# An adaptive-norm transformer block: the stage ahead of attention, put in another order

**Profile.** The page is one execution under the profiler, slowest core; times in us unless marked ns, Lnnn a source line. Parts: engine busy times, 40 slices in busy tenths (PEclk is TensorE's granted clock), DMA queues, the critical chain, the costliest instruction groups (busy, mean ns, idle before and its releaser), DMA issues.

```text
span 780.7 us, 9870 instructions; the slowest of 8 cores (756.6 to 780.7 us)
## 1 busy us (share of the span) xinstructions
PE 618.1 (79%) x3788; PEld 402.3 (52%) x3788; DVE 470.9 (60%) x928; ACT 303.9 (39%) x549; POOL 295.1 (38%) x167
## 2 busy tenths in 40 slices
PE   1765949579729655399898987679999989998997
PEld 1654838468617433245343443234544445776876
DVE  5892686655626635167778679337777563356533
ACT  1425554536400010155454453235655543335220
POOL 1751353123531132064554445216565735361000
PEclk9986998978978977599797898859999999998999
DMA  8995357561464544403032050040300041550001
GB/s 245 329 303 190 81 160 245 190 214 66 153 147 109 129 97 81 135 1 83 1 85 52 2 136 1 2 81 1 83 2 2 32 137 64 199 183 11 27 28 55
DMA packets 57746, 80.84 MB, mean 104 GB/s; under 512 B 41249, under 2 KB 41505, under 8 KB 53090
## 3 DMA queue, kind: packets, MB, share of 16 engines
q1 hardware_dynamic: 57698, 80.20, 35.5%
HBM read 69.56 MB, written 10.49 MB: 103 GB/s over the span
## 4 chain that ended last, share of the span: by engine, by line
PE 49%; DMA 18%; DVE 15%; POOL 6%; ACT 5%; SPq 3%; issue 3%; DVEq 0%; POOLq 0%
PE ps L1452 11%; PE ps L1466 9%; PE ps L1429 8%; PE ps L1601 7%; DMA pair<-in_wmodT 7%; DVE pair L1020 6%; PE ps L1477 4%; DMA wq_full<-in_wq 3%; DMA qst<-shift_row 3%; PE ps L1386 2%; ACT x L841 2%; PE ps L1398 2%; PE ps L1501 2%; DMA stage_g<-in_wT 2%; DMA q_scratch<-qhl 2%
## 5 line engine op out<-in xcount | busy, mean ns | idle before, releaser
L945 ACT ACTIVATE probs<-ps 128x512 f32<-128x512 f32 (+1 forms) x320 | 160.6, 533 | 190.9 <-PE ps L1455 98.9
L798 POOL TENSOR_TENSOR probs<-probs,probs 128x1920 f32<-128x1920 f32 (+3 forms) x64 | 153.9, 2411 | 159.5 <-ACT probs L945 139.4
L1147 DVE TENSOR_REDUCE maxp<-ps 128x1 f32<-128x512 f32 x192 | 127.7, 683 | 91.3 <-PE ps L1429 90.4
L1452 PE MATMUL ps<-qst,kst 98*128 98x512 f32 (+1 forms) x320 | 138.1, 441 | 30.5 <-DMA qst<-shift_row 29.6
L1429 PE MATMUL ps<-kst,qst 96*128 96x512 f32 (+2 forms) x320 | 131.9, 430 | 37.8 <-DVE maxp L1147 16.1
L1452 PEld LDWEIGHTS ps<-qst,kst 98*128 98x128 f32 x320 | 64.8, 204 | 107.3 <-issue 47.1
L1429 PEld LDWEIGHTS ps<-kst,qst 96*128 96x128 f32 x320 | 67.7, 214 | 48.2 <-DVE maxp L1147 18.2
L1466 PE MATMUL ps<-probs,v 128*32 128x512 f32 (+15 forms) x1024 | 91.6, 432 | 0.3 <-ACT probs L945 0.2
L1020 DVE SCALAR_TENSOR_TENSOR pair<-pair,silu_row 128x1024 f32<-128x1024 f32 x48 | 83.0, 1752 | 12.4 <-DMA pair<-in_wmodT 12.3
L1150 DVE CUSTOM_DVE_ANT_0 ps<-ps,mask_f 128x128 f32<-128x128 f32 (+3 forms) x128 | 62.4, 495 | 42.8 <-PE ps L1429 42.2
L1386 PE MATMUL ps<-hT,wk 128*128 128x512 f32 x192 | 59.8, 448 | 26.3 <-DVE xcos L1076 17.2
(11 more groups left out here) (120 smaller groups left out, 695.1 us busy)
## 6 DMA issues: line engine op xcount, KB each, us to landing
pair<-in_wmodT SPq DMA_DIRECT2D x24, 1024.0 KB, 10.6
x<-in_x SPq DMA_DIRECT2D x16, 512.0 KB, 13.1
kst<-k_scratch SPq DMA_DIRECT2D x24, 256.0 KB, 6.9
qst<-q_scratch SPq DMA_DIRECT2D x24, 256.0 KB, 4.9
wq_full<-in_wq SPq DMA_DIRECT2D x8, 512.0 KB, 7.7
k_scratch<-qhl SPq DMA_DIRECT2D x8, 512.0 KB, 3.9
q_scratch<-qhl SPq DMA_DIRECT2D x32, 128.0 KB, 2.8
stage_g<-in_wo SPq DMA_DIRECT2D x8, 512.0 KB, 3.4
```

Source lines behind the costliest of these rows:

```text
L798: nc.gpsimd.tensor_tensor(both, both, probs[second % PB][:, 2 * j + 1:NT, :, :], ALU.add).then_inc(pair_added, 1)
L945: nc.scalar.activation(probs[tile % PB][:, u0:u1, :, :].rearrange("p u h r -> p (u h r)"), s_exp[exp_buf(n)][:, 0:(u1 - u0) * P], ACT.Exp, ...
L1147: nc.vector.tensor_reduce(found, rows_in, AX.X, ALU.max).then_inc(max_taken, 1)
L1452: ins = nc.tensor.matmul(s_exp[exp_buf(n)][:, 0:(u1 - u0) * P], kst[i][0:3 * D + 2, k * P:(k + 1) * P], qst[i][0:3 * D + 2, u0:u1, :], sta ...
```

**Old kernel.**

| | us |
|---|---|
| median of 3 runs | 775.13 |
| the profiled execution | 782.5 |
| its span, slowest core | 780.7 |
| spans of the 8 cores | 756.6 to 780.7 |
| PE / DVE / ACT / POOL busy in the span | 618.1 / 470.9 / 303.9 / 295.1 |
| granted TensorE clock, mean of the slowest core | 0.884 |
| the same from 225 to 307 us (query stage) | 0.78 |
| the same from 307 to 325 us (up to the first exponentials) | 0.57 |

**Computes.**

```python
mod = (_silu(c) @ wmod).reshape(2, 6, 1, -1)          # c 2x1024, wmod 1024x6144
sa, ca, ga, sb, cb, gb = (mod[:, i] for i in range(6)) # ga, gb: kept at 0.25 or more in size
h = _layernorm(x) * (1 + ca) + sa                      # x 2x2048x1024
x = x + ga * attention(h, Wq, Wk, Wv, Wo)              # causal, rope, 32 heads, 8 kv heads of 32
h = _layernorm(x) * (1 + cb) + sb
x = x + gb * ffn(h, W, b, A, B, gate_w, gate_b)        # linear + the chosen low-rank branch
```

**Change tried.** Silu rows stay in two PSUM banks and are read from there by the modulation blocks; the four value accumulators of a chunk share two banks, each cleared by a product of zeros first. Values go ahead of keys in the first block of a chunk. GpSimd makes all low parts of the normed rows. The query weights get eight homes instead of four buffers. The last 8 modulation blocks move from attention to query blocks 1 to 3, and the gates' store from group 4 to group 0. Early maxima start at piece 28 of 64 instead of 20, behind a wait for all modulation, and the first shift is turned at piece 56. The last two query stores come behind the first shift's DMA.

```diff
-WQ_BUFS = 4
+WQ_AT = (128, 136, 56, 64, 96, 104, 112, 120)
-OWN_TURNS = (0, 0, 0, 1, 1, 1, 2, 3)
+OWN_TURNS = (0, 0, 0, 0, 0, 1, 2, 3)
+OWN_LAST = [KB - 2, KB - 1]
-LATE_AT = {(ch, k): n for ch in (1, 2, 3) for k, n in zip(range(3, KB), (1, 2, 2, 2, 1))}
+LATE_AT = {(ch, k): n for ch in (1, 2, 3) for k, n in zip(range(1, KB - 1), (1, 1, 2, 2, 1, 1))}
+LATE_OWN = {1: 2, 2: 3, 3: 3}
+OWN_BANKS = (2, 3, 0, 1, 0, 1, 2, 3)
-EARLY_FIRST = 20
+EARLY_FIRST = 28
+TURN_PIECE = 56
-LATE_STEP = [NS + 5, NS + 15, NS + 25, NS + 35, 2 * NS + 8, 2 * NS + 18, 3 * NS + 8, 3 * NS + 18]
-GATE_STEP = LATE_STEP[-1] + 5
+GATE_STEP = 10
...
-        acc = ps[:, 0:6, :]
+        acc = ps[:, 0:4, :]
+        silu_rows = ps[:, 4:6, :]
...
 SyncE:
                 def load_wq(m):
                     if m < 2:
                         sp.wait_ge(mod_done, LEAD)
-                    elif m < WQ_BUFS:
+                    elif m < KVB + 2:
                         sp.wait_ge(tp_done, TURN_NO[NKV - 1, KB - 1] + 1)
                     else:
-                        sp.wait_ge(acc_done, KV_UNITS + m - WQ_BUFS + 1)
+                        sp.wait_ge(acc_done, KV_UNITS)
...
+                load_rope(OWN)
+                load_wq(4)
+                load_pair(LEAD + LATE_EARLY)
+                load_pair(LEAD + LATE_EARLY + 1)
                 for m in range(KVB):
+                    store(NKV - 1, m)
+                load_pair(LEAD + LATE_EARLY + 2)
+                load_wq(5)
+                load_pair(LEAD + LATE_EARLY + 3)
...
                 load_k(0)
-                for m in range(QB):
-                    if m and m + 3 < QB:
-                        load_wq(m + 3)
+                store(OWN, 0)
+                load_q(0)
+                load_wq(6)
+                store(OWN, 1)
+                load_wq(7)
+                store(OWN, 2)
+                sp.wait_ge(mod_done, NPAIR)
+                load_q(1)
+                load_k(1)
+                for m in range(3, QB - 2):
                     store(OWN, m)
...
                 for g in range(HKV):
                     shift_rows(g)
-                    if g in (2, 3):
-                        load_pair(LEAD + LATE_EARLY + g)
-                    if g == GATE_GROUP:
+                    if g == 0:
+                        for m in range(QB - 2, QB):
+                            store(OWN, m)
+                        load_q(2)
+                        load_k(2)
+                        sp.wait_ge(scores_ready, GATE_STEP)
                         sp.wait_ge(mod_final, 3)
...
 VectorE, query stage:
                     if m and k == 1:
                         rotate(OWN, m - 1)
+                        for _ in range(LATE_OWN.get(m, 0)):
+                            mod_late()
+                        if m == max(LATE_OWN):
+                            finish_mod()
...
 TensorE:
+                    if k == 0 and a % 2 == 0:
+                        nc.tensor.matmul(acc[:, KVB + a // 2, :], zeros_b[:, 0:P], zeros_b[:, :], start=True, stop=False)
...
                     rows_ready(ch, k)
-                    keys_part(ch, 0, k)
                     if k:
-                        keys_part(ch, 1, k)
+                        for m in range(KVB):
+                            keys_part(ch, m, k)
                     for a in range(TT):
                         values_part(ch, a, k)
                     if k == 0:
-                        keys_part(ch, 1, k)
+                        for m in range(KVB):
+                            keys_part(ch, m, k)
                 for piece, (m, k) in enumerate(Q_PIECES):
+                    if piece < len(OWN_LAST):
+                        turn(OWN, OWN_LAST[piece])
                     query_part(m, k)
                     if piece == EARLY_FIRST:
-                        pe.wait_ge(v_free, NT)
+                        pe.wait_ge(mod_done, NPAIR)
                         pe.wait_ge(h_hi, len(TURNS))
-                        pe.wait_ge(mask_done, 1)
                     for r in early_at(piece):
                         use_ring(r)
-                pe.wait_ge(rot_free, NROT)
+                pe.wait_ge(rot_free, NROT - 2)
```

More of the change, by code:

```diff
@@ L42 @@
 LATE_EARLY = 12
+MOD_LATE = LATE - LATE_EARLY
 NPAIR = LEAD + LATE
@@ L82, in turns_at @@
     return out
-TURNS = [(0, 0), (0, 1)] + [turn for slot in SLOTS for turn in turns_at(*slot)]
+TURNS = [(0, 0), (0, 1)] + [turn for slot in SLOTS for turn in turns_at(*slot)] + [(OWN, k) for k in OWN_LAST]
 TURN_NO = {turn: s for s, turn in enumerate(TURNS)}
[L89 to L96, removed]
 def part_of(k):
@@ L104, in rot_no @@
     return ch * KVB + m
-LATE_AT = {(ch, k): n for ch in (1, 2, 3) for k, n in zip(range(3, KB), (1, 2, 2, 2, 1))}
+LATE_AT = {(ch, k): n for ch in (1, 2, 3) for k, n in zip(range(1, KB - 1), (1, 1, 2, 2, 1, 1))}
+LATE_OWN = {1: 2, 2: 3, 3: 3}
+assert sum(LATE_AT.values()) == 2 * LATE_EARLY and sum(LATE_OWN.values()) == 2 * MOD_LATE
+OWN_BANKS = (2, 3, 0, 1, 0, 1, 2, 3)
 UNITS_PER_STEP = CH // P
@@ L163, with early_piece @@
 Q_PIECES = [(m, k) for m in range(QB) for k in range(KB)]
-EARLY_FIRST = 20
+EARLY_FIRST = 28
+TURN_PIECE = 56
+def early_piece(i):
+    turn = next(j for j, r in enumerate(EARLY) if RING[r][3] is None)
+    if i < turn:
+        return EARLY_FIRST + i * (TURN_PIECE - EARLY_FIRST) // turn
+    return TURN_PIECE + (i - turn) * (len(Q_PIECES) - TURN_PIECE) // (len(EARLY) - turn)
 def early_at(piece):
-    n = len(Q_PIECES) - EARLY_FIRST
-    j = piece - EARLY_FIRST
-    return EARLY[len(EARLY) * j // n:len(EARLY) * (j + 1) // n] if j >= 0 else []
+    return [r for i, r in enumerate(EARLY) if early_piece(i) == piece]
 RING_AT = {s: [r for r, use in enumerate(RING) if use[0] == s] for s in range(ALL_STEPS)}
@@ L286, in program @@
         wv_full = at(112 + 8, "wv_full", [P, KB, KV])
[L287 to L290, removed]
+        wq = [at(a, f"wq{i}", [P, 2, KB, P], F32R) for i, a in enumerate(WQ_AT)]
+        wq_full = [at(a + 4, f"wq_full{i}", [P, KB, P]) for i, a in enumerate(WQ_AT)]
+        pair = [at(a, f"pair{i}", [P, 2, C]) for i, a in enumerate((48, 72, 128, 136, 80, 88, 16, 24))]
         diag = at(16, "diag", [P, KB, P])
@@ L328, in program @@
         ones = small("ones", [P, P])
+        zeros_b = small("zeros_b", [1, CH], BF16)
         c_t = small("c_t", [P, KB])
@@ L372, in program @@
         kv_in = [sem(f"kv_in{p}") for p in range(len(KV_PARTS))]
-        wq_in = [sem(f"wq_in{b}") for b in range(WQ_BUFS)]
+        wq_in = [sem(f"wq_in{b}") for b in range(QB)]
         whi_done = sem("whi_done")
@@ L595, in _ @@
                 load_pair(7)
-                load_rope(0)
-                sp.dma_start(mask_f[:, :], io["mask"]).then_inc(mask_in, 16)
                 load_pair(LEAD)
                 load_pair(LEAD + 1)
+                load_rope(0)
                 load_x(2, range(TT))
+                sp.dma_start(mask_f[:, :], io["mask"]).then_inc(mask_in, 16)
                 load_wq(0)
                 load_wq(1)
-                for m in range(KVB):
-                    store(0, m)
-                load_rope(1)
@@ L606, in _ @@
[L606 to L618, removed]
+                for ch in range(1, NKV):
+                    for m in range(KVB):
+                        store(ch - 1, m)
+                    load_rope(ch)
+                    load_pair(LEAD + 4 * ch - 2)
+                    load_pair(LEAD + 4 * ch - 1)
+                    if ch < NKV - 1:
+                        load_pair(LEAD + 4 * ch)
+                        load_x(ch + 2, range(TT))
+                        load_pair(LEAD + 4 * ch + 1)
+                    else:
+                        load_wq(2)
+                        load_wq(3)
@@ L753, in _ @@
                     lows(turns_at(ch, k))
-                    if k == (5 if ch == 0 else 2):
+                    if k == (3 if ch == 0 else 2):
                         root(ch + 1)
[L756 to L763, removed]
+                    if ch == 1 and k in (5, 6):
+                        weight_low(KV_SPLITS + k - 5)
+                lows((OWN, k) for k in OWN_LAST)
+                weight_low(KV_SPLITS + 2)
+                low_rot(rot_no(NKV - 1, 0))
+                low_rot(rot_no(NKV - 1, 1))
+                weight_low(KV_SPLITS + 3)
+                pool.wait_ge(mod_done, LEAD + LATE_EARLY)
+                pool.wait_ge(wlo_done, KV_SPLITS + 4)
+                nc.gpsimd.memset(f32(kst[0][3 * D:3 * D + 2, :]), 1.0).then_inc(ones_done, 1)
+                pool.wait_ge(ones_done, 1)
+                for m in range(QB - 1):
+                    low_rot(rot_no(OWN, m))
+                    if m + 4 < QB:
+                        weight_low(KV_SPLITS + m + 4)
+                    if m == 4:
                         pool.wait_ge(acc_done, KV_UNITS)
-                        pool.wait_ge(mod_done, LEAD + LATE_EARLY)
-                        pool.wait_ge(wlo_done, KV_SPLITS + WQ_BUFS)
-                        for i in range(NST):
```

(84 more changed lines are left out.)

103 lines of the change are left out of this document (47 added, 56 removed).

**Predicted.** The prediction took a serial loop of weight loads, buffers and stores to set the pace between key/value products and first exponential; 28 + 6 + 8 + 5 = 47 us saved gave 728 us, 8 times in 10 between 700 and 755.

**Effect.** Run time went down by 15.3%.

The kernel after takes 657.71 us, the median of its runs, beside 775.68 us for the kernel before; the ratio is 0.8466, with a 95% interval of 0.836 to 0.8572. That is 118 us less, where 47 were forecast.

A forecast was written before the change was run, and what follows sets the result against it.

The forecast's parts named there:

- Chunks, forecast 5 us net: Key and value products: values ahead of keys saves waits for rotations, GpSimd's low parts cost something back; 5 us net.
- the new order of keys and values: In the chunks, values ahead of keys cover part of the 17.2 us that key products waited for rotations.
- the low parts' move to GpSimd: GpSimd takes over all low parts, which costs something back; within the 5 us net.
- 6 us for the blocks: In attention, eight modulation blocks leave VectorE; about 6 us saved.
- 8 for the gates' store: Store moves to the first group, removing a 17.0 us shift-row wait beside it; perhaps 8 us for the slowest core.
- TensorE fills most of that time anyway: In attention, TensorE is busy most of the time the eight blocks take on VectorE, so only about 6 us saved.
- The wait of 17.0 us for a shift row: One of two waits making 29.6 us, placed beside the gates' store; moving that store saves perhaps 8 us.
- Query stage, forecast 25 to 30 us: Between key/value products and first exponential, own weight homes start six loads early and break the serial loop; 25 to 30 us.
- should hide part of the last gap: End of the query stage: the shift's transfer, moved among the query products, hides part of the last gap; no separate size.
- The rival for a slower end: Query stage: wait for late modulation and queued loads holds TensorE about 40 us, eats the recovered 36; about 785 us; slower 0.07.

**Why the prediction was wrong: direction right, gain less than half of the measured one.**

The forecast was 728 us, between 700 and 755; measured were 657.7. No single part carries the 118 us. The main cause is that TensorE stood waiting behind VectorE's work, both in the chunks and in attention, and behind a chain of DMA issues in between. The pieces that were measured, each by undoing it or trying it alone: 32 us for the late modulation and the gates out of attention (for 8 us more in the query stage), 21 us for the eight weight homes, 15 us for the silu rows in PSUM, 9 us for the low parts on GpSimd, and 7 us more when these last two and the order of keys, values and late blocks are undone together.

- **The clock, forecast nothing.** The forecast had no term for TensorE's granted clock, though the figures of before showed 0.78 in the query stage. With fewer waits the clock rose from 0.875 to 0.955 in the chunks, from 0.770 to 0.870 in the query stage and from 0.920 to 0.985 in attention, and nearly the same products kept TensorE busy for 7.6, 8.1 and 19.0 us less: 35 us of the 124 that these stages lost.
- **Chunks, forecast 5 us net, measured 48: the step that failed worst.** The forecast priced the new order of keys and values, and took the low parts' move to GpSimd as a cost. It was the other way round. With the old order alone put back the first query product moved by 1.1 us; with 15 of the 40 low parts back on VectorE it came 9.2 us later. The silu rows in PSUM had no term at all. With the rows copied to SBUF again the first query product came 15.3 us later, and the kernel took 667.0 us. The trace of before told it: the 40 blocks in its chunks have a mean of 1624 ns, while the shortest of all 48 took 1206 ns (slowest core, 0 to 205 us).

```profile
L1020 DVE SCALAR_TENSOR_TENSOR pair<-pair,silu_row 128x1024 f32<-128x1024 f32 x40 | 63.8, 1624 | 12.4 <-DMA pair<-in_wmodT 12.3
```

A mean a third above the shortest, with one shape alone, is a block that is held by something. It was held by GpSimd's tensor operations: with the row in SBUF, blocks that began while one ran took 1854 ns on average, and all others at most 1227. With the row in PSUM the longest of 48 is 1223 ns on a core where the SBUF source gave 3348. How much of the 15.3 us came through VectorE's longer blocks and how much through GpSimd's longer operations is not separated.
- The Trainium skill, "SBUF — State Buffer", section "Who interferes with whom", states that a VectorE instruction with two inputs in SBUF contends with a GpSimd instruction that reads SBUF, and one with at most one such input, outside the two-port modes, does not. The trace agrees on both sides: with the row in SBUF the blocks reach 3348 ns and GpSimd's low parts take 1584 ns on average; with the row in PSUM they stay under 1224 and take 1314.
- **Attention, forecast 6 us for the blocks and 8 for the gates' store, measured 37.** The step that failed was "TensorE fills most of that time anyway". By busy time that was so, 313.1 of 336.4 us, and the busy time misled: it was itself stretched, at a granted clock of 0.920, and fell to 294.1 us at 0.985. What stalled TensorE is that the maxima pass through a ring of three banks that VectorE must empty, and eight blocks of 2.4 us in VectorE's queue hold it up. With blocks, gate arithmetic and store put back into attention, and the silu rows in SBUF, it took 333.6 us instead of the 301.2 with the rows in SBUF alone: 16.5 us more idle time of TensorE and 14.7 us more busy time. Without them the median group after the first takes 36.0 us, and TensorE of core 0 was busy without a break from 276 to 456 us.
- **The wait of 17.0 us for a shift row was put in the wrong place.** The forecast set it beside the gates' store in group 4. It is the wait ahead of the first group, on every core; the one at the gates was 12.6 us, on the slowest core alone. The 8 us forecast for the gates' store came from the wrong wait, so it is luck that the group with the store put back was 6.5 us longer. A list of waits sums over the span; split by window it shows two.
- **Query stage, forecast 25 to 30 us, measured 39.** The mechanism was right: buffers, loads and stores in one loop. Eight homes alone in the kernel before gave 20.8 us. The term that was too small is that the early shift "should hide part of the last gap": that gap is the wait of 17 us ahead of the first group, and it vanished whole.
- The rival for a slower end, TensorE held some 40 us in the query stage by the wait for all modulation, came about on a small scale. On every core TensorE stood 16.1 to 19.1 us ahead of the first maxima, until the first queries had landed, and the last modulation block ended 1.8 to 3.0 us before that. With the eight blocks, their loads and that wait moved out, TensorE stood there 8.1 to 11.2 us, and the stage was 8 us shorter.
- **Open:** some 15 us of the chunks. In the kernel before, transposes waited 17.7 us for ScalarE's normed rows, after 2.9 us, and 4.6 us with the rows in SBUF, the 15 low parts on VectorE and the old order all put back; so the norm in two halves and the earlier loads are likely, but neither was tried alone. The early turn of the first shift, about 17 us, is read from the traces and was not run alone.

**What to carry to other kernels.**

Where one form of instruction has a mean far above its shortest, ask what holds it before pricing the work around it; moving one operand to another memory may be worth more than moving the work. An in-order engine that feeds a short ring may have no free time, even at two thirds busy as VectorE was here (227 of 336 us of attention): side work belongs where nobody waits for that engine, and its price is read from a stretch without it (36.0 us a group) rather than from the busy share. A busy TensorE need not be one at full speed: read its busy time together with the granted clock of the stretch. And a wait summed over the span is to be split by window before it is tied to a cause.

**What the runs showed of the hardware.**

- A VectorE block of 128x1024 with one input in SBUF and one in PSUM took 1196 to 1223 ns in all 48 cases, 25 of which began while GpSimd ran a tensor operation; with both in SBUF the same block took 1207 to 3348 ns. There the 21 blocks that began while GpSimd ran none stayed under 1228 ns, even where one began later, and GpSimd's low parts became a fifth longer (1314 to 1584 ns on average).
- The Trainium skill, "VectorE: DVE Perf Modes", section "Rules for kernel authors", advises for elementwise work on a matmul's output either to read PSUM at the plain rate or to copy it to SBUF first where many operations follow. Here 48 operations follow, and the copy costs: the medians are 1217 and 1223 ns, and with the copy the chunks are 15.3 us longer (168.4 beside 153.1). The measurement decides.
- The granted clock fell after TensorE had waited, so a wait cost more than its own length: nearly the same products of attention took 313.1 us of busy time before, at 0.920, and 294.1 after, at 0.985. In attention of the kernel before, core 0 waited 2.9 us for maxima between 402 and 420 us; in the 18 us after that TensorE was busy throughout, at a mean granted clock of 0.69, and 93 products are recorded. In the kernel after, 36 us without a wait, at 1.00 (2.4 GHz), hold 292. First the two stretches of before, then the one of after.

```profile
402.00:420.00 18.00, 15.12 (x103) 7.30 (x107) 14.94 (x24) 9.16 (x18) 4.90 (x3) 0.84 0.38 86
420.00:438.00 18.00, 18.00 (x93) 7.54 (x97) 10.91 (x23) 7.49 (x14) 9.50 (x4) 0.69 0.00 0
```

```profile
384.00:420.00 36.00, 36.00 (x292) 17.51 (x291) 27.14 (x65) 21.13 (x43) 21.52 (x11) 1.00 0.20 46
```
